# A Mamba, attention and expert layer on one core: first unit over three PSUM banks, shares gathered with rows, work moved between engines

## The chip, the cores and the metric

One Trainium2 chip, one core. The metric is the device time of the whole program in microseconds (us), the median of three runs.

## The reference, cut to what matters

x has 8 sequences of 256 tokens with 256 channels (2048 tokens, all fp32). Three blocks follow each other, each with a residual and a LayerNorm behind it.

```python
x = layernorm(x + attn_ref(x))            # two Mamba layers, then a LayerNorm with weights
x = layernorm(x + xattn_ref(x, ctx, ctx)) # cross attention, 16 query heads on 4 key heads of 16
x = layernorm(x + ffn_ref(x))             # 8 experts, top 2
# Mamba layer: xc, z = split(h @ in_w.T); xc = silu(conv4(xc) + cb)
#   dt, B, C = split(xc @ xp_w.T); dt = softplus(dt @ dtp_w.T + dtp_b); A = -exp(A_log)
#   h[t] = exp(dt*A) * h[t-1] + dt*xc*B[t];  y[t] = sum_n h[t,n]*C[t,n] + xc*D
#   x = x + (y * silu(z)) @ out_w.T       # 512 channels, 16 states
# experts: mask = top-2 shares (rows 0 to 7 also get column sums); xin = mask*x
#   final = sum_e mask[e] * (gelu(xin @ w1[e] + b1[e]) @ w2[e] + b2[e])
```

## The kernel before, in words

All instructions of an engine stand in one list and wait on semaphores; the order is written by hand.

**Mamba (`mamba`).** Eight units (two layers, four segments of 512 tokens), each of 32 steps: 16 states for each of two halves q of the 512 channels. In step i ScalarE makes the decays dA (`decays`, L407, PSUM, two buffers), GpSimd the inputs dBu = du * B (`inputs`, L523, three buffers; it waits until the scan three steps back is done), VectorE the scan (L271) and the product hC = h * C (L280), and TensorE adds hC to Y by a product with the identity (`add`, L638, twice two passes). The row of C comes from TensorE (`row_c`, L624) into the PSUM bank Cp, for the next step, once the product before it is done. In TensorE's list a step is: row of C for step i+1, what the table `AT` puts in this step, add of step i. The rows of B go through DRAM: SP stores them (`store_rows`), and reads groups of four back, broadcast to 128 partitions (`b_group`, ring of two).

Beside the steps of unit u the next unit v is prepared, placed by `AT`: transposes, in_proj, conv (four taps as products with diagonal matrices), silu, x_proj, dt_proj, and a softplus whose correction, masking, minus, plus and dt_x run on VectorE (L243, L249) and GpSimd (L500, L506, L512). All its products go through the one PSUM bank W; each waits until the last was read (`w_free` and `use`). Unit 0 has nobody to hide behind: it is prepared in turn before the first scan. In step 1 VectorE does scan, gate of the last unit's second half (L264), hC, masked (L249); in step 17 the gate of the first half; in step 21 `statistics` of the unit after next.

**Attention (`cross`).** Eight batches, software-pipelined over 16 head-steps (b, h). VectorE takes maxima of scores (L969), TensorE makes scores (L1311) and keyed scores (L1331), ScalarE exponents (L1168). For batch e = b + 3 GpSimd rotates queries and keys from h = 6 (`rotate`, L837 to L848); then VectorE splits keys into bf16 parts at h = 12 (`k_parts`, `k_last`, L934 to L957) and copies v (L939), `q_rest` stands at h = 13 (L946), `q_last` at 15 (L962). GpSimd's weigh and add_bias of batch p = b - 1 stand at h = 12 (L1075, L1079), VectorE's `add_up` of p, which waits for both, at h = 14 (L909). TensorE's turn_k waits for the logits' bias (L1043, VectorE, h = 13).

**Experts (`moe`).** Each of 4096 (token, choice) pairs gets a cell in up to 39 slots of 128 rows. One-hot matrices at_cell and at_row (32 of 128 x 128, L1797) give by 32 products the token of each cell (`index`, L1656), and by 32 more, with share_of (L1813) in three bf16 parts, its share (`rank`, L1661). GpSimd gathers rows of tokens by indirect DMA (L1924, ring of six), VectorE scales them (L1842), TensorE transposes and multiplies (L1592, L1604, L1615), VectorE scales again (L1856), GpSimd scatters (L1929). At the end SP loads the two results of each token in four chunks, VectorE and GpSimd add, GpSimd takes the power for the deviation (L1957), ScalarE normalises (L1743), SP stores.

## Time and profile before

| | us |
|---|---|
| median of three runs | 1538.51 |
| lowest, highest | 1537.35, 1551.87 |
| profiled execution, its own time | 1539.82 |
| its span, first to last instruction | 1538.0 |
| VectorE, TensorE, GpSimd, ScalarE busy | 1283.0, 1231.2, 973.4, 867.7 |
| first scan starts | 83.66 |
| Mamba ends, attention ends (about) | 1086, 1373 |
| last scatter issued | 1505.5 |

Busy time counts instructions of an engine, not how fast it works in them; durations of rows in a timeline are those of a merged run of equal instructions (x4 is four of them), and what stands in brackets is the idle time before the first and what ended it. DVE is VectorE, ACT ScalarE, PE TensorE, POOL GpSimd.

### The profile page before, as it was taken

What the parts mean: (1) busy time and instruction counts of PE and PEld (TensorE: products, weight loads), DVE (VectorE), ACT (ScalarE), POOL (GpSimd) and SP (SyncE); (2) the same over time, 40 slices, a digit from 0 to 9 for tenths busy, and PEclk for the clock granted to TensorE, in tenths of its full rate; (3) what the DMA queues carried; (4) which work ended last, traced back from release to release, by engine and by line L of the source; (5) the groups of instructions that cost most, each with busy time, mean ns of one, the idle gap of its engine ahead of it and who ended that gap; (6) DMA issues with size and microseconds to landing.
All of it is one profiled execution on the core that took longest, in us unless ns stands there. A gap on an engine that the chain in (4) does not pass through costs nothing. (4 is left out here: it accounts for less than half of the span.)

```text
span 1538.0 us, 15502 instructions
## 1 busy us (share of the span) xinstructions
PE 1231.2 (80%) x4736; PEld 636.5 (41%) x4736; DVE 1283.0 (83%) x1538; ACT 867.7 (56%) x1434; POOL 973.4 (63%) x641
## 2 busy tenths in 40 slices
PE   5479879979988988998998998767358778847990
PEld 2134334344443433433434444323245455426880
DVE  2189999999998999999999999999468887566764
ACT  2564855665577575475566667532138777733452
POOL 0196796687697678669668768764344643225775
PEclk9679989999999999999999999999668988966995
DMA  4112112121112112211212121210610000001335
GB/s 137 55 55 82 56 55 82 56 82 65 73 55 99 65 56 82 82 56 55 82 56 82 55 83 55 82 67 15 230 64 17 15 16 16 17 14 49 94 94 173
DMA packets 28713, 104.94 MB, mean 68 GB/s; under 512 B 5229, under 2 KB 12663, under 8 KB 19800
## 3 DMA queue, kind: packets, MB, share of 16 engines
q1 hardware_dynamic: 24888, 94.65, 17.4%
q0 software_dynamic: 3744, 9.31, 2.1%
q8 instruction: 38, 0.62, 0.2%
q14 instruction: 43, 0.35, 0.1%
HBM read 95.10 MB, written 9.57 MB: 68 GB/s over the span
## 5 line engine op out<-in xcount | busy, mean ns | idle before, releaser
L523 POOL TENSOR_TENSOR dBu<-du,brow 128x1024 f32<-128x1024 f32 x256 | 609.2, 2387 | 176.8 <-DVE h L271 176.7
L271 DVE TENSOR_TENSOR_SCAN h<-dA,dBu 128x1024 f32<-128x1024 f32 x256 | 584.3, 2282 | 19.6 <-ACT dA L407 11.9
L638 PE MATMUL Y<-hC,ident 128*128 128x512 f32 x1024 | 500.7, 612 | 13.6 <-DVE yz L264 12.1
L407 ACT ACTIVATE dA<-dt,nega 128x510 f32<-128x510 f32 x512 | 329.9, 679 | 152.9 <-DVE h L271 151.7
L280 DVE TENSOR_TENSOR hC<-h,Cp 128x1024 f32<-128x1024 f32 x256 | 312.4, 1220 | 20.5 <-PE Cp L624 13.1
L638 PEld LDWEIGHTS Y<-hC,ident 128*128 128x128 f32 x1024 | 196.7, 196 | 241.6 <-issue 235.5
L624 PE MATMUL Cp<-bc,pick 96*128 96x512 bf16 x256 | 100.0, 391 | 112.3 <-DVE hC L280 111.6
L577 PE MATMUL W<-hT,inw 128*128 128x512 f32 x256 | 124.4, 609 | 4.8 <-ACT cv L342 2.6
L587 PE MATMUL W<-xp,tapw 128*128 128x512 f32 (+3 forms) x256 | 118.3, 590 | 2.9 <-ACT xp L336 2.9
L624 PEld LDWEIGHTS Cp<-bc,pick 96*128 96x128 bf16 x256 | 25.0, 98 | 230.3 <-DVE hC L280 186.8
L969 DVE TENSOR_REDUCE at_top<-ap_scores 128x2 f32<-128x512 f32 x128 | 86.4, 683 | 31.1 <-PE ap_scores L1311 30.9
L1068 POOL TENSOR_SCALAR at_vare<-at_mv 128x2 f32<-128x2 f32 x32 | 7.6, 237 | 125.8 <-DVE at_mv L897 125.8
L342 ACT ACTIVATE cv<-W,chan,unit 128x512 f32<-128x512 f32 x32 | 24.9, 777 | 105.9 <-PE W L587 105.9
L1168 ACT ACTIVATE at_prob<-ap_keyed 128x512 f32<-128x512 f32 x128 | 74.7, 592 | 8.0 <-PE ap_keyed L1331 7.8
L587 PEld LDWEIGHTS W<-xp,tapw 128*128 128x128 f32 x256 | 48.2, 189 | 60.0 <-issue 54.1
L577 PEld LDWEIGHTS W<-hT,inw 128*128 128x128 f32 x256 | 48.9, 194 | 56.3 <-issue 48.8
L614 PE MATMUL W<-outw,yz 128*128 128x256 f32 x256 | 68.2, 416 | 2.2 <-DVE yz L264 1.3
L1331 PE MATMUL ap_keyed<-at_qT,at_kT 99*128 99x256 bf16 x256 | 53.3, 297 | 12.9 <-ACT at_prob L1168 12.3
L1311 PE MATMUL ap_scores<-at_kT,at_qT 96*128 96x256 bf16 x256 | 54.7, 298 | 10.5 <-DVE at_top L969 3.4
L1924 POOL DMA_INDIRECT mo_got<-mo_tokens,mo_source x39 | 43.6, 1117 | 30.8 <-DVE mo_source L1805 19.2
L243 DVE SCALAR_TENSOR_TENSOR soft<-cv,soft 128x1024 f32<-128x1024 f32 x16 | 20.4, 1283 | 50.4 <-ACT cv L392 50.4
L614 PEld LDWEIGHTS W<-outw,yz 128*128 128x128 f32 x256 | 53.0, 208 | 15.9 <-issue 5.7
(244 smaller groups left out, 1781.8 us busy)
## 6 DMA issues: line engine op xcount, KB each, us to landing
brow<-bc_rows SPq DMA_DIRECT2D x64, 1024.0 KB, 4.7
mo_w<-in_w SPq DMA_DIRECT2D x2, 2048.0 KB
at_rope<-in_rope SPq DMA_DIRECT2D x1, 2240.0 KB, 14.5
inw<-in_inw SPq DMA_DIRECT2D x2, 1024.0 KB, 6.7
at_ctxT<-in_ctxT SPq DMA_DIRECT2D x8, 256.0 KB, 2.7
mo_tokens<-x SPq DMA_DIRECT2D x8, 256.0 KB, 2.1
att<-mo_results SPq DMA_DIRECT2D x4, 512.0 KB, 6.9
mo_second<-mo_results SPq DMA_DIRECT2D x4, 512.0 KB, 7.8
```

Source lines behind the costliest of these rows:

```text
L271: dve.tensor_tensor_scan(flat(h[:, g % 2]), flat(dA[g % 2][:]), flat(dBu[:, g % 3]), 0.0, ALU.mult, ALU.add).then_inc(S["scan_done"], 1)
L280: dve.tensor_tensor(hC[:, g % 2], h[:, g % 2], Cp[:].unsqueeze(1).broadcast_to([P, HM, SEG]), ALU.mult).then_inc(S["hc_v"], 1)
L407: ins = act.activation(first(dA[g % 2][:, m, :]), first(dt[:, slot(u, q), m, :]), ACT.Exp, scale=nega[:, layer(u), q * HM + m, n:n + 1])
L523: pool.tensor_tensor(dBu[:, g % 3], du[:, q], brow[:, g % (RING * GROUP)].unsqueeze(1).broadcast_to([P, HM, SEG]), ALU.mult).then_inc(S["d ...
L577: ins = pe.matmul(W[:], inw[:, k, m * P:(m + 1) * P], hT[:, k, :], start=(k == 0), stop=(k == KD - 1))
L587: ins = pe.matmul(batches(W[:])[:, :, late:], tapw[:, TAPS - 1 - late, m], batches(xp[:, m % 2])[:, :, 0:SEQ - late], start=(late == 0), s ...
L614: ins = pe.matmul(W[:, part * DM:(part + 1) * DM], yz[:, slot(u, m // HM), m % HM, j * P:(j + 1) * P], outw[layer(u)][:, m, :], start=(m = ...
L624: pe.matmul(Cp[:], pick[:, i % DS, :], bc[:, u % 2, :], start=True, stop=True).then_inc(S["c_ready"], 1)
L638: ins = pe.matmul(Y[:, m], ident[:], hC[:, g % 2, m], start=(i % DS == 0), stop=(i % DS == DS - 1))
L969: dve.tensor_reduce(top[:, v % 2, :, g], SC[g % 2][:], AX.X, ALU.max, negate=True).then_inc(S["top"], 1)
L1168: act.activation(prob[:, h % (2 * QUAD)], ST_[h % 2][:], ACT.Exp).then_inc(S["prob"], 1)
L1311: ins = pe.matmul(SC[g % 2][:, j], qT[0:PR, v % 2, g, j * P:(j + 1) * P], kT[0:PR, v % 2, g // GRP, :], start=True, stop=True)
```

## The change

- Unit 0's products rotate over the banks W, Y[0], Y[1] (`bank`, `opened`), in an order with in_proj one tile ahead of conv; the first logarithm follows the first plus-one; correction, minus, masked, plus and dt_x of its first half stand on VectorE.
- In the steps 1, 17, 19 and 21 of each unit (`POOLED`) the product hC is GpSimd's (`output`), two steps late in its list, with a C row read from DRAM (`c_row`, rows of C are stored too). TensorE makes no row of C for them. h has three buffers.
- For batches 1 to 7 `k_parts` (h = 11), `k_last` (12) and `q_last` (15) stand on GpSimd, the copy of v at h = 8 on VectorE.
- The tokens table gets four more columns (two expert numbers, two shares; `tag`), stored in one DMA that the gathers wait for. `weigh` picks a row's share with three small operations per pair of slots. share_of and its 32 products are gone.
- 14 of the 32 at_row come from ScalarE: absolute distance, then Relu(1 - distance).
- The end goes by spans of 3, 5, 5 and 3 tiles. SP loads first results, ScalarE's queue second ones. GpSimd adds whole spans but the first; the deviation is a square root on ScalarE and a reciprocal on VectorE, and shifts(c - 1) stand inside combine(c).

```diff
+        POOLED = (1, 17, 19, 21)
-        h = sb("h", [P, 2, HM, SEG])
+        h = sb("h", [P, 3, HM, SEG])
+        FIRST = (0, 1, 2, 4, 3, 6, 5, 8, 7, 9, 10, 11, 12, 13, 14)
+        def bank(v, n):
+            return (W[:], Y[:, 0], Y[:, 1])[n % 3] if v == 0 else W[:]
+        def opened(eng, v, n):
+            after(eng, "w_free", n - 2 if v == 0 else n)
...
+            def c_row(v, i):
+                c = products(v * HS + i, True)
+                after(sp, "hc_p", c - CRING + 1)
+                k, n = divmod(DS + i % DS, GROUP)
+                sp.dma_start(crow[:, c % CRING, :],
+                             rows[v % 2, k:k + 1, n * SEG:(n + 1) * SEG].broadcast_to([P, SEG])).then_inc(S[f"c_in{c % CRING}"], 16)
...
                     b_group(v, k)
+                    for i in range(k * GROUP, (k + 1) * GROUP):
+                        if by_pool(i):
+                            c_row(v, i)
...
+                if by_pool(i):
+                    return
                 dve.wait_ge(S["scan_done"], g + 1)
-                dve.wait_ge(S["c_ready"], g + 1)
+                dve.wait_ge(S["c_ready"], products(g, False) + 1)
...
+            dve.tensor_tensor(first, first, soft[:, chans(0)], ALU.subtract).then_inc(S["minus"], 1)
             masked(0, 0)
...
+            dve.tensor_tensor(first, first, lnu[:, chans(0)], ALU.add).then_inc(S["dtd"], 1)
...
+            dve.tensor_tensor(du[:, 0], first, xc[:, slot(0, 0)], ALU.mult).then_inc(S["dud"], 1)
+            correction(0, 1)
...
+            def output(u, i):
+                g = u * HS + i
+                c = products(g, True)
+                pool.wait_ge(S[f"c_in{c % CRING}"], 16 * (c // CRING + 1))
+                pool.wait_ge(S["scan_done"], g + 1)
+                after(pool, "y_done", g - 1)
+                pool.tensor_tensor(hC[:, g % 2], h[:, g % 3], crow[:, c % CRING].unsqueeze(1).broadcast_to([P, HM, SEG]),
+                                   ALU.mult).then_inc(S["hc_p"], 1)
...
-            minus(0, 0)
-            plus(0, 0)
-            dt_x(0, 0)
                 for i in range(HS):
                     inputs(u, i)
+                    if i >= 2 and by_pool(i - 2):
+                        output(u, i - 2)
...
                     if i + 1 < HS:
-                        row_c(u, i + 1)
+                        if not by_pool(i + 1):
+                            row_c(u, i + 1)
...
+                n = turned_to(b, h, 11)
+                if n:
+                    k_parts(pool, n, S["own_p"], own_p)
...
+    SPANS = ((0, 3), (3, 8), (8, 13), (13, 16))
+    ROWS_ACT, ROWS_FIRST = 14, 4
...
+            sp.wait_ge(S["tagged"], 1)
+            sp.dma_start(tokens[:, DM:].rearrange("(t p) c -> p t c", p=P), tag[:]).then_inc(S["kept"], 16)
...
+                for g in range(first, end):
+                    ins = act.activation(far[:, g - ROWS_DVE], lane[:], ACT.Abs, scale=-1.0, bias=row[:].rearrange("p k t -> p (k t)")[:, g:g + 1])
...
+                act.activation(at_row[:, first:end], far[:, first - ROWS_DVE:end - ROWS_DVE], ACT.Relu, scale=-1.0, bias=one[:, 0:1]).then_inc(S["by_act"], 1)
...
+                act.activation(vare[:, at], mv[:, at, 1], ACT.Sqrt, bias=eps[:, 0:1]).then_inc(S["root"], 1)
+            root(0)
+            for c, (t0, t1) in enumerate(SPANS):
+                if c + 1 < len(SPANS):
+                    root(c + 1)
                 act.wait_ge(S["shift"], c + 1)
...
+                do(dve.tensor_tensor(out, got[:, a:a + w, DM:DM + TOP],
+                                     whose[:, 2 * j:2 * j + w].unsqueeze(2).broadcast_to([P, w, TOP]), ALU.is_equal))
+                do(dve.tensor_tensor(out, out, got[:, a:a + w, DM + TOP:], ALU.mult))
+                do(dve.tensor_reduce(share[:, 2 * j:2 * j + w], out, AX.X, ALU.add))
...
+            pool.wait_ge(S["kept"], 16)
             pool.wait_ge(S["sources"], 1)
```

## Rows read from the trace of the kernel before

**Rows 1.** Windows: stretch, its us, busy us per engine, TensorE's granted clock, DMA.

```profile
60.00:80.00 20.00, 3.98 (x5) 0.60 (x3) 4.51 (x3) 12.57 (x13) 6.81 (x3) 0.50 0.07 28
...
83.66:1086.40 1002.74, 886.64 (x2231) 394.71 (x2231) 959.18 (x633) 594.14 (x861) 740.54 (x340) 0.97 0.19 67
...
1418.70:1506.50 87.80, 82.43 (x538) 72.20 (x537) 55.66 (x126) 40.28 (x137) 66.88 (x66) 1.00 0.30 89
```

**Rows 2.** Groups of 83.66 to 1086 us: busy, mean ns | idle before, releaser.

```profile
L523 POOL TENSOR_TENSOR dBu<-du,brow 128x1024 f32<-128x1024 f32 x255 | 606.9, 2388 | 176.7 <-DVE h L271 176.7
...
L280 DVE TENSOR_TENSOR hC<-h,Cp 128x1024 f32<-128x1024 f32 x256 | 312.4, 1220 | 20.5 <-PE Cp L624 13.1
```

**Rows 3.** Timeline of the start: start us, us, engine, line, operation.

```profile
38.11 1.98 PE L577 MATMUL W<-hT,inw 128*128 128x512 f32 x4 [0.87 <-ACT cv L342]
...
40.78 3.68 PE L587 MATMUL W<-xp,tapw 128*128 128x512 f32 x8 [0.69 <-ACT xp L336]
...
44.50 0.78 ACT L342 ACTIVATE cv<-W,chan,unit 128x512 f32<-128x512 f32 x1 [3.77 <-PE W L587]
...
53.40 1.12 PE L604 MATMUL W<-low,dtw 16*128 16x512 f32 x2 [0.69 <-ACT low L376]
...
65.42 0.68 ACT L383 ACTIVATE dt<-W,chan 128x512 f32<-128x512 f32 x1
...
74.08 2.15 DVE L249 SCALAR_TENSOR_TENSOR lnu<-cv,lnu 128x1024 f32<-128x1024 f32 x1 [1.14 <-ACT lnu L396]
76.38 2.34 POOL L506 TENSOR_TENSOR dt<-dt,lnu 128x1024 f32<-128x1024 f32 x1 [1.23 <-DVE lnu L249]
...
83.66 2.29 DVE L271 TENSOR_TENSOR_SCAN h<-dA,dBu 128x1024 f32<-128x1024 f32 x1 [7.43 <-POOL dBu L523]
```

**Rows 4.** Timeline of step 1 of one unit, GpSimd and VectorE.

```profile
336.90 4.66 POOL L523 TENSOR_TENSOR dBu<-du,brow 128x1024 f32<-128x1024 f32 x2
...
340.79 1.86 DVE L249 SCALAR_TENSOR_TENSOR lnu<-cv,lnu 128x1024 f32<-128x1024 f32 x1
```

**Rows 5.** Timeline of steps 16 to 22 of the same unit.

```profile
397.73 3.58 PE L587 MATMUL W<-xp,tapw 128*128 128x512 f32 x8
...
403.33 1.22 DVE L280 TENSOR_TENSOR hC<-h,Cp 128x1024 f32<-128x1024 f32 x1 [1.07 <-PE Cp L624]
...
406.93 2.52 ACT L407 ACTIVATE dA<-dt,nega 128x510 f32<-128x510 f32 x4
...
417.18 2.28 DVE L271 TENSOR_TENSOR_SCAN h<-dA,dBu 128x1024 f32<-128x1024 f32 x1
```

**Rows 6.** Timeline of the attention, two batches.

```profile
1200.90 1.59 POOL L848 TENSOR_TENSOR at_rot<-at_rot,at_qkv 128x640 f32<-128x640 f32 x1
...
1203.48 1.43 DVE L954 CAST at_kp<-at_rest 128x128 bf16<-128x128 f32 x2
...
1208.68 0.68 DVE L909 TENSOR_TENSOR x<-att,x 128x512 f32<-128x512 f32 x1
...
1237.19 0.63 PE L1281 MATMUL ap_work<-at_identb,at_kp 128*96 128x128 bf16 x4 [2.72 <-DVE mo_lg L1043]
```

**Rows 7.** Timeline of the routing and the first expert step.

```profile
1385.50 5.29 DVE L1797 TENSOR_SCALAR mo_at_row<-mo_lane,mo_row 128x128 bf16<-128x128 bf16 x32
...
1393.75 4.18 DVE L1813 TENSOR_TENSOR mo_share_of<-mo_at_cell,mo_wpart 128x1248 bf16<-128x1248 bf16 x3
1394.12 5.04 POOL L1924 DMA_INDIRECT mo_got<-mo_tokens,mo_source  x1 [0.30 <-issue]
...
1401.58 0.20 DVE L1824 TENSOR_TENSOR mo_share<-mo_share,mo_rank 128x39 f32<-128x39 f32 x1
...
1404.82 3.78 PE L1604 MATMUL mo_h<-mo_xT,mo_w1t 128*128 128x128 f32 x16 [0.79 <-DVE mo_xT L1849]
...
1418.69 1.02 POOL L1929 DMA_INDIRECT mo_results<-mo_back,mo_target  x1 [6.47 <-DVE mo_back L1856]
```

**Rows 8.** Timeline of the end, ScalarE.

```profile
1529.97 4.04 ACT L1743 ACTIVATE x<-x,mo_shift,mo_rstd 128x256 f32<-128x256 f32 x8 [1.69 <-DVE mo_shift L1912]
```

More of the change, by code:

```diff
@@ L113, in mamba @@
         S = {n: ctx.enter_context(nc.semaphore(n)) for n in """pow x_in x_rest small_in w_in inw_in start diag own_v ve scaled xn_ready
-            w_full w_free xp_ready cv_ready tap_diag units xc_ready zs_ready rows_out b_in0 b_in1 parts
-            expn one corr lnu_ready masked minus dtd dud expd dbud scan_done hc_v c_ready y_init y_done yzd""".split()}
+            w_full w_free xp_ready cv_ready tap_diag units xc_ready zs_ready rows_out b_in0 b_in1 c_in0 c_in1 parts
+            expn one corr lnu_ready masked minus dtd dud expd dbud scan_done hc_v hc_p c_ready y_init y_done yzd""".split()}
         LW, LB = 0, 1
@@ L140, in use_out, with products, product_done @@
             return first_use(at) + M + (PREP if at + 1 < UNITS else 0) + (OUT if u == UNITS - 1 else 0) + w
+        by_pool = lambda g: g % HS in POOLED
+        def products(g, pool):
+            halves = [i for i in range(HS) if by_pool(i) == pool]
+            return (g // HS) * len(halves) + sum(i < g % HS for i in halves)
+        def product_done(eng, g):
+            if g >= 0:
+                eng.wait_ge(S["hc_p" if by_pool(g) else "hc_v"], products(g, by_pool(g)) + 1)
         def after(eng, name, value):
@@ L289, in _ @@
             statistics(1)
-            for q in range(2):
-                correction(0, q)
-            masked(0, 0)
+            correction(0, 0)
+            first = dt[:, slot(0, 0)]
+            dve.wait_ge(S["corr"], 1)
+            dve.wait_ge(S["w_free"], use(0, DT + HM - 1) + 1)
+            dve.tensor_tensor(first, first, soft[:, chans(0)], ALU.subtract).then_inc(S["minus"], 1)
+            masked(0, 0)
+            dve.wait_ge(S["minus"], 1)
+            dve.wait_ge(S["masked"], 1)
+            dve.tensor_tensor(first, first, lnu[:, chans(0)], ALU.add).then_inc(S["dtd"], 1)
+            dve.wait_ge(S["dtd"], 1)
+            dve.wait_ge(S["xc_ready"], M)
+            dve.tensor_tensor(du[:, 0], first, xc[:, slot(0, 0)], ALU.mult).then_inc(S["dud"], 1)
+            correction(0, 1)
             for u in range(UNITS):
@@ L428, in _ @@
                 plus_one(0, q)
-            for q in range(2):
                 logs(0, q)
@@ L1047, in _ @@
                 n = turned_to(b, h, 15)
-                if n is not None:
-                    q_last(n)
+                if n == 0:
+                    q_last(dve, n)
                 for early in range(2):
@@ L1118, in _ @@
                     add_bias(1, x, p, "p_")
+                n = turned_to(b, h, 15)
+                if n:
+                    q_last(pool, n)
         @block.scalar
@@ L1535, in moe @@
         shift = sb("shift", [P, TILES])
-        half = sb("half", [P, CT])
+        eps = sb("eps", [P, 1])
         rank = pb("rank")
@@ L1544, in moe @@
         CS = OP[0][0:EXP, 0:TOP]
-        S = {n: ctx.enter_context(nc.semaphore("m_" + n)) for n in """own router_exp picked ranked masks
-            cells own_cells shares_of rows sources targets shares experts few
-            masks_turned masks_copied done scaled x_turned x_copied w1_ready w2_ready hidden gelu product back means variance both rstd shift normed stored""".split()}
-        loads = [ctx.enter_context(nc.semaphore(f"m_back{c}")) for c in range(CHUNKS)]
+        S = {n: ctx.enter_context(nc.semaphore("m_" + n)) for n in """own by_act picked ranked masks
+            cells rows sources tagged kept experts few
+            masks_turned masks_copied done scaled x_turned x_copied w1_ready w2_ready hidden gelu product back means root eps both shift normed stored""".split()}
+        loads = [ctx.enter_context(nc.semaphore(f"m_back{c}")) for c in range(len(SPANS))]
         block = ctx.enter_context(nc.Block())
```

305 lines of the change are left out of this document (162 added, 143 removed).

## The prediction, made before the change was run

> **What bounds the kernel now.** I read the stretches first, then the groups of the scan stage, then single pieces of the timeline. The stage of the Mamba units (83.7 to 1086.4 us) is 1002.7 of 1538.0 us; VectorE is busy for 959.2 of it, TensorE for 886.6, GpSimd for 740.5, at a granted clock of 0.97 [rows 1]. A step is one scan (2.29 us) [rows 3] and one product hC (1.22 us), 256 of each, so 898 us of VectorE; what it waits for in front of the products is TensorE's row of C, 13.1 us in all. GpSimd makes 256 dBu of 2.39 us and idles 176.7 us before them [rows 2]. So VectorE is first and TensorE close behind, and the question at each place is which of them is late. Ahead of the stage stands a serial start of 83.7 us [rows 3]; behind it 264 us of attention, where VectorE, TensorE and ScalarE wait for each other in turn, then the experts. Their loop runs from 1418.7 to 1506.5: 66 GpSimd instructions (indirect DMAs) in 87.8 us, one every 1.33, GpSimd without a pause worth the name and TensorE busy 82.4 [rows 1].
>
> All terms are in us of the profiled execution (span 1538.0, its own time 1539.8, which is 1.3 above the median of 1538.5).
>
> **First unit over three banks: -7.** Today a tile of the first unit takes 7.2 (in_proj starts at 38.11, cv ends at 45.28), because TensorE's 1.98 and 3.68 wait for two copies in turn [rows 3]. With three banks TensorE runs back to back at 5.2 to 5.7 a tile: 3 x 2.0, about 0.9 at the two transposes and 0.4 at the first tile. Both ends: -5 and -8. The silu and x_proj behind it don't change.
>
> **dt of the first unit: -5.** 53.40 to 66.10 is 12.7 for four tiles, product and two reads in turn [rows 3]. With three banks ScalarE is the limit: four pairs of 0.6 to 0.7 each, 5.3, plus the first product, 1.1, and 1.3 more at the half clock (0.50 from 60 to 80 us) that the products meet today [rows 1]: 7.7. Ends: -4 and -6.5.
>
> **Logarithms and the dt chain on VectorE: -5.** The first logarithm comes before the second plus-one: -1.1. Behind it masked (2.15, side by side with GpSimd's minus), plus (2.34), dt_x and dBu (2.3 each on GpSimd) lead from 74.08 to the scan at 83.66, 9.6 [rows 3]. On VectorE, with GpSimd idle, I put masked, plus and dt_x at 1.2 each (the product's 1.22) [rows 2], then one dBu: 6.0. So -3.6. In the first unit GpSimd then catches up by 0.5 only. Sum of the start: -17; cover behind it: the broadcast of B lands long before.
>
> **32 products on GpSimd: -11, not -39.** Removed from VectorE are 32 x 1.22 = 39.0 [rows 2]. Added to GpSimd are 32 of about 2.36, 9.4 per unit of some 117, against 22 of idle time. I walked one unit.
> Step 1: masked follows the gate. It starts at 340.79 and takes 1.86, and GpSimd's two dBu end at 336.90 + 4.66 = 341.56, so it ran only for the last 1.09: it had waited for GpSimd [rows 4]. The new product takes exactly the slot of the second dBu (both wait for scan 1). VectorE arrives 1.1 earlier and waits 1.1 longer: gain 0 in all eight units.
> By the Trainium skill (SBUF - State Buffer, section Who interferes with whom) a VectorE instruction with two SBUF inputs is blocked for the whole of a GpSimd instruction that reads SBUF; the trace agrees by the 1.86 for 1.09. Without the rule step 1 would give 8 x 1.2 more, 1487 instead of 1497.
> Steps 17, 19, 21: from step 6 to 21 TensorE has no gap. A step there is row of C 0.2, extra work 1.7, sum 1.7, so 3.65 against VectorE's 3.46; step 16 with both convolution parts holds 3.58 of extra, and hC(18) waits 1.07 for its row [rows 5]. Moving products takes only rows of C from TensorE, 0.2 each. Scan 20 waits in addition for the decays behind silu (dA at 406.93, 1.3 each), which hang on that convolution [rows 5]. So 17 and 19 together give 0.2. Scan 21 loses its product and TensorE has slack by then: scan 22, now at 417.18, comes 1.0 earlier [rows 5]. 1.2 per unit for seven units, 8.4. The last unit prepares nothing: 19 and 21 pay 1.2 each, 17 lies behind the gate: 2.4. GpSimd in steps 17 to 22 needs 9 x 2.36 = 21.2 where VectorE needs 17.5; its lead of two dBu (two steps, 6.9) pays the 3.7. What is queued behind a product that waits is the next dBu, and SP's C rows stand ahead of a B group with 12 us to spare (it lands in about 5). Ends: -36 (all but a few paid in full) and +10 (dBu late in each unit).
>
> **Key parts and q_last on GpSimd: -9.** Seven batches lose about 3.3 of VectorE each. The casts pay for GpSimd: 1.43 for two that need 0.36 [rows 6]. But the new chain is one queue: rotation ends at 1200.90 + 1.59 = 1202.5, key parts about 2.3 (casts and subtractions of 128 columns, 0.25 to 0.45 each), the power 1.0, weigh and bias 2.6, so 1208.4, and add_up, now at 1208.68, can't start before [rows 6]. The first kind of batch so gains only what follows (0.7 from q_last and up to 0.9 of a wait for scores), 1.6 at most. Where TensorE waits 2.72 for the logits' bias queued behind the casts [rows 6], 2 or so. 7 x 1.3 = 9. Ends: 0 less 2 (the queue paces, power late) and -20.
>
> **Shares with rows: -4.** Gone are three share_of (4.18) and the gather beside them that took 5.04 instead of 1.0 [rows 7]. New order: index done, sources at 1392.3, two gathers to 1395.1, landing 3.1 after issue, weigh 3 x 0.2 (as the share operations, 0.20) [rows 7], two scalings, transposes, copy: up(0) at 1400.1 instead of 1404.82. The first scatter (1418.69) and the loop paced by GpSimd move by the same -4.7 [rows 7, 1]. The 0.6 of each pair fits in the 5.2 to 5.3 of a step, except for the last two, in the tail: +0.8. The tags are 2048 rows of 16 bytes, written from 1377.4 on; GpSimd waits for them. A store of 256 rows landed in 2.1; at 0.03 to 0.09 per row and engine, 128 each, they take 6 to 14 where 14.9 are free: 0, at worst +2.
> **One-hot rows: 0.** 32 at_row end at 1390.79 [rows 7]. ScalarE from 1382.7: 14 short ones at 0.3, Relu of 512 and 1280 columns (0.68 for 512) [rows 3], place_of 1.4: 8.1, so 1390.8. Ends -1 and +1.
> **End in spans: 0.** All loads issue together as before; GpSimd now adds five tiles in about 3.0 for the second span, and VectorE waits for it, which eats the ops it saves. ScalarE still normalises eight tiles after the last moments, 4.04 [rows 8], as root(3) stands ahead of span 2. Ends -2 and +2.
>
> Sum: -17 - 0.5 - 11 - 9 - 4 = -41.5; 1538.5 - 41.5 = 1497.
>
> **Rivals.** (B) VectorE alone sets the pace: 28 more us from the products, 1469. For it: VectorE is busy 96%; against: TensorE's unbroken stretch. Chance 0.15. (C) Both moves to GpSimd pay nothing, since its queue delivers add_up and dBu just as late: 1497 + 11 + 9 = 1517. For it: the 1208.4 against 1208.68; against: 176.7 of idle time. 0.2. (D) The other side: GpSimd paces the scan, because a product stands ahead of each dBu that the next scan needs. Place: steps 17 to 22 of each unit. It starts once the lead is under 3.7, and the kernel is slower than before if a product then costs over 0.94 net (30 us of other gains over 32). If all cost their 2.36: 1497 + 11 + 75 = 1583. Against: 0.7 of idle before a dBu on average, 1.0 outside the crowded steps. 0.03. (E) The change doesn't shorten the start, because the scan then waits for B rows or weights: 1514. 0.05.
> Forecast 0.57: its own range 1486 to 1508. With B's and C's near sides: 1479 to 1514. About 1% (15 us) is what a measurement can tell from no change. Faster by over 1% (under 1523): 0.94; within: 0.03; slower: 0.03.
>
> **What would show it.** First scan near 66.5. Masked in step 1 ends as late after scan 1 as now. hC(18) waits about as long or longer for its row; scan 22 comes 1 earlier; units 1.2 shorter. add_up waits for GpSimd's bias. Second gather near 1.0, first up 4.7 nearer to the index. Wrong, if unit periods shrink by over 3, if VectorE waits for dBu, or if GpSimd's first gather waits for the tags.

## The result and the profile after the change

The changed kernel takes 1518.63 us (median of five runs, 1516.3 to 1524.55) against 1538.51. The ratio is 0.9854 with a 95% interval of 0.9827 to 0.9882, so it is 1.2 to 1.7% faster. The forecast was 1497 with a range of 1479 to 1514: the sign is right, the gain is about half of the 41.5 us that were forecast (19.9 by the medians, 22.5 by the ratio) and the time lies outside the range. The profiled execution took 1524.55 (span 1522.5), the longest of the five. The times of the kernel before scatter too: on the chips of the experiments its medians were 1542.8 to 1547.2. So the stages are compared in the profiles, and the totals by ratio.

Windows of the changed kernel: the Mamba stage from the first scan to the end of the last, and the expert loop from the first to the last scatter (columns as in [rows 1]).

```profile
65.62:1054.80 989.18, 877.89 (x2159) 388.69 (x2159) 924.75 (x597) 594.94 (x861) 819.23 (x372) 0.96 0.21 76
...
1397.20:1488.00 90.80, 84.20 (x538) 73.69 (x537) 62.41 (x173) 40.31 (x137) 65.28 (x66) 0.98 0.30 87
```

Groups of the page of the changed kernel, the scan stage's (line, engine, operation, count | busy, mean ns of one | idle before and what ended it):

```profile
L574 POOL TENSOR_TENSOR dBu<-du,brow 128x1024 f32<-128x1024 f32 x256 | 614.3, 2413 | 115.3 <-DVE h L308 102.2
...
L319 DVE TENSOR_TENSOR hC<-h,Cp 128x1024 f32<-128x1024 f32 x224 | 273.4, 1221 | 36.0 <-PE Cp L688 29.7
...
L583 POOL TENSOR_TENSOR hC<-h,crow 128x1024 f32<-128x1024 f32 x32 | 76.3, 2386 | 27.0 <-DVE h L308 27.0
```

Against [rows 2] VectorE has 32 products less, 39 us, and waits 16.6 us more for TensorE's rows of C (29.7, was 13.1). The product costs 2.39 on GpSimd, as assumed.

The span cut at events that both kernels have (each is a difference of two starts in the timelines; the last column is what the forecast's term was):

| stretch | before | changed | difference | forecast |
|---|---|---|---|---|
| start to first scan | 83.66 | 65.62 | -18.0 | -17 |
| first to last scan | 986.60 | 986.91 | +0.3 | -11.5 |
| last scan to last add_up | 294.56 | 296.44 | +1.9 | -9 |
| to the first gather | 27.78 | 28.13 | +0.35 | 0 |
| to the first scatter | 26.09 | 20.11 | -6.0 | -4.7 |
| to the last scatter | 86.81 | 90.65 | +3.8 | +0.8 |
| to the end | 32.50 | 34.64 | +2.1 | 0 |
| span | 1538.0 | 1522.5 | -15.5 | -41.5 |

Timeline of the start of the changed kernel, ScalarE, VectorE and GpSimd (it answers to [rows 3]):

```profile
36.94 0.78 ACT L391 ACTIVATE cv<-W,chan,unit 128x512 f32<-128x512 f32 x1 [2.64 <-PE W L650]
...
50.77 0.73 ACT L433 ACTIVATE dt<-Y,chan 128x512 f32<-128x512 f32 x1
...
58.38 1.22 DVE L286 SCALAR_TENSOR_TENSOR lnu<-cv,lnu 128x1024 f32<-128x1024 f32 x1
59.70 1.23 DVE L337 TENSOR_TENSOR dt<-dt,lnu 128x1024 f32<-128x1024 f32 x1
...
62.27 7.87 POOL L574 TENSOR_TENSOR dBu<-du,brow 128x1024 f32<-128x1024 f32 x3 [12.98 <-DVE du L340]
...
65.62 2.29 DVE L308 TENSOR_TENSOR_SCAN h<-dA,dBu 128x1024 f32<-128x1024 f32 x1 [2.30 <-POOL dBu L574]
```

The chain is the one that was forecast: masked, plus and dt_x at 1.22 to 1.23 each, one dBu, then the scan, at 65.6 where 66.5 was said. The first dBu took 3.25 instead of 2.35, side by side with VectorE's correction of the second half. (In the other profiles of kernels with this start the first scan is at 63.3 to 67.8.)

The crowded steps of unit 2, VectorE (answers to [rows 5]):

```profile
387.32 1.22 DVE L319 TENSOR_TENSOR hC<-h,Cp 128x1024 f32<-128x1024 f32 x1 [1.98 <-PE Cp L688]
...
392.25 2.29 DVE L308 TENSOR_TENSOR_SCAN h<-dA,dBu 128x1024 f32<-128x1024 f32 x1 [1.51 <-ACT dA L457]
...
400.49 2.28 DVE L308 TENSOR_TENSOR_SCAN h<-dA,dBu 128x1024 f32<-128x1024 f32 x1
```

hC(18) waits 1.98 for its row instead of 1.07, scan 20 waits for decays behind silu, and scan 22 comes 0.9 us earlier after scan 16 than before: both are the forecast's signs. From scan to scan the three products give 1.13 at step 17, take 0.91 back at 18 and give 0.67 at 21, in each of the units 0 to 5.

Attention of the changed kernel: GpSimd's key parts and bias of the second batch and q_rest beside them, add_up of the first batch, and TensorE in the second (answers to [rows 6]):

```profile
1216.11 0.53 POOL L932 CAST at_kp<-at_rest 128x128 bf16<-128x128 f32 x2
...
1218.34 1.44 POOL L1147 TENSOR_TENSOR x<-x,at_wb 128x512 f32<-128x512 f32 x1
...
1217.20 2.86 DVE L1030 TENSOR_TENSOR at_rest<-at_rot,at_qp 128x256 f32<-128x256 f32 x2
...
1192.61 1.07 DVE L1003 TENSOR_TENSOR x<-att,x 128x512 f32<-128x512 f32 x1 [1.94 <-POOL x L1147]
...
1220.99 0.63 PE L1362 MATMUL ap_work<-at_identb,at_kp 128*96 128x128 bf16 x4 [2.95 <-DVE mo_lg L1115]
```

q_rest of the same batch in the kernel before:

```profile
1235.52 0.75 DVE L946 TENSOR_TENSOR at_rest<-at_rot,at_qp 128x256 f32<-128x256 f32 x2
```

The casts are gone from VectorE, but q_rest, the two subtractions behind them, now takes 2.86 where it took 0.75: it runs beside GpSimd's casts, weigh and bias, and ends 0.3 us after the last of these. Behind it stands the logits' bias, and TensorE waits 2.95 for that, as it waited 2.72 before.

VectorE's groups in 200 us of the attention (1100 to 1300), changed kernel:

```profile
L1037 DVE TENSOR_REDUCE at_top<-ap_scores 128x2 f32<-128x512 f32 x115 | 77.5, 683 | 37.1 <-PE ap_scores L1392 36.6
...
L996 DVE SCALAR_TENSOR_TENSOR at_shift<-at_mv,at_rstd 128x2 f32<-128x2 f32 x21 | 10.2, 484 | 5.7 <-POOL at_rstd L1143 5.7
L1030 DVE TENSOR_TENSOR at_rest<-at_rot,at_qp 128x256 f32<-128x256 f32 x14 | 9.4, 711 | 0.4 <-ACT at_qp L1223 0.4
```

The same groups of the kernel before, the same 200 us of work (1118 to 1318):

```profile
L969 DVE TENSOR_REDUCE at_top<-ap_scores 128x2 f32<-128x512 f32 x117 | 79.2, 683 | 27.0 <-PE ap_scores L1311 26.8
...
L902 DVE SCALAR_TENSOR_TENSOR at_shift<-at_mv,at_rstd 128x2 f32<-128x2 f32 x21 | 9.3, 443 | 2.8 <-POOL at_rstd L1071 2.8
...
L946 DVE TENSOR_TENSOR at_rest<-at_rot,at_qp 128x256 f32<-128x256 f32 x14 | 5.2, 416 | 0.0
```

VectorE now waits 9.8 us more for TensorE's scores and 2.9 more for GpSimd's deviations, and q_rest takes 4.2 more. Two batches hold most of these 4.2 (2.86 and 1.47 for a q_rest, 0.75 to 0.84 in the others). VectorE is busy for 142.4 us of this stretch, 157.2 before.

Experts and end of the changed kernel: gathers, first product, the wait in the tail, and the end (answers to [rows 7, 8]):

```profile
1377.10 1.22 POOL L2035 DMA_INDIRECT mo_got<-mo_tokens,mo_source  x1 [19.55 <-DVE mo_source L1912]
1378.62 0.96 POOL L2035 DMA_INDIRECT mo_got<-mo_tokens,mo_source  x1 [0.30 <-issue]
...
1384.40 3.50 PE L1689 MATMUL mo_h<-mo_xT,mo_w1t 128*128 128x128 f32 x16 [0.78 <-DVE mo_xT L1958]
...
1469.87 0.16 DVE L1941 TENSOR_TENSOR mo_mine<-mo_got,mo_whose 128x4 f32<-128x4 f32 x1 [4.42 <-DMA mo_got<-mo_tokens,mo_source]
...
1499.58 2.87 POOL L2060 TENSOR_TENSOR att<-att,mo_second 128x1280 f32<-128x1280 f32 x1 [10.73 <-DMA mo_second<-mo_results]
...
1502.49 1.49 DVE L2011 TENSOR_TENSOR x<-x,att 128x1280 f32<-128x1280 f32 x1 [4.20 <-POOL att L2060]
...
1503.32 3.39 POOL L2060 TENSOR_TENSOR att<-att,mo_second 128x1280 f32<-128x1280 f32 x1 [0.87 <-DMA mo_second<-mo_results]
...
1504.22 2.51 DVE L2025 SCALAR_TENSOR_TENSOR mo_shift<-mo_mv,mo_rstd 128x3 f32<-128x3 f32 x1
```

The second gather takes 0.96 instead of 5.04 with share_of gone, and the first product comes 7.3 us after the first gather (was 12.2): 4.9 nearer, where 4.7 was forecast. The first scatter comes 6.0 nearer; of that, 3.8 is lost in the loop and 2.1 at the end. In the end VectorE makes the shift of the first span, three numbers per partition, in 2.51 us where the later ones take 0.16 to 0.17: it ends with GpSimd's add of the third span (1503.32 + 3.39 = 1506.71).

### The profile page after: what moved, and what is told of

Same layout as the page of the kernel before. It is cut to its first block and busy times, and to the rows that moved or that the text cites. A ratio compares the mean times of both kernels' runs of the same rounds, so it can differ in the third digit from the quotient of the medians.

```text
span 1522.5 us, 15540 instructions
## 1 busy us (share of the span) xinstructions
PE 1226.2 (81%) x4672; PEld 635.5 (42%) x4672; DVE 1243.7 (82%) x1484; ACT 876.5 (58%) x1455; POOL 1059.8 (70%) x724
## 5 line engine op out<-in xcount | busy, mean ns | idle before, releaser
L702 PE MATMUL Y<-hC,ident 128*128 128x512 f32 x1024 | 508.8, 621 | 46.8 <-DVE yz L301 25.5
L319 DVE TENSOR_TENSOR hC<-h,Cp 128x1024 f32<-128x1024 f32 x224 | 273.4, 1221 | 36.0 <-PE Cp L688 29.7
L688 PE MATMUL Cp<-bc,pick 96*128 96x512 bf16 x224 | 89.1, 398 | 69.1 <-DVE hC L319 68.5
L639 PE MATMUL W<-hT,inw 128*128 128x512 f32 x244 | 120.1, 615 | 4.4 <-ACT hT L377 2.8
L650 PE MATMUL W<-xp,tapw 128*128 128x512 f32 (+1 forms) x240 | 110.8, 589 | 0.0
L583 POOL TENSOR_TENSOR hC<-h,crow 128x1024 f32<-128x1024 f32 x32 | 76.3, 2386 | 27.0 <-DVE h L308 27.0
L2035 POOL DMA_INDIRECT mo_got<-mo_tokens,mo_source x39 | 38.9, 998 | 31.1 <-DVE mo_source L1912 19.6
```

Of the source, the lines that this page charges most:

```text
L319: dve.tensor_tensor(hC[:, g % 2], h[:, g % 3], Cp[:].unsqueeze(1).broadcast_to([P, HM, SEG]), ALU.mult).then_inc(S["hc_v"], 1)
L583: pool.tensor_tensor(hC[:, g % 2], h[:, g % 3], crow[:, c % CRING].unsqueeze(1).broadcast_to([P, HM, SEG]), ALU.mult).then_inc(S["hc_p"], 1)
L639: ins = pe.matmul(to, inw[:, k, m * P:(m + 1) * P], hT[:, k, :], start=(k == 0), stop=(k == KD - 1))
L650: ins = pe.matmul(batches(bank(v, use(v, IX + 2 * m + 1)))[:, :, late:], tapw[:, TAPS - 1 - late, m], batches(xp[:, m % 2])[:, :, 0:SEQ - ...
L688: pe.matmul(Cp[:], pick[:, i % DS, :], bc[:, u % 2, :], start=True, stop=True).then_inc(S["c_ready"], 1)
L702: ins = pe.matmul(Y[:, m], ident[:], hC[:, g % 2, m], start=(i % DS == 0), stop=(i % DS == DS - 1))
```

## The experiments

All are edits of the changed kernel unless said otherwise. Stretches are those of the table above. A "half clock" of the last column is a fall of the granted clock to 0.5 that begins in step 23 of a unit, lasts some 7 us or more, and makes the scans of steps 24 to 27 come later; what one costs is read from the periods of the scans there. Shorter or later falls near these steps stand in every profile, "none" included, and cost the scans of units 0 to 6 at most some 0.4 us each: in the kernel before the mean granted clock is 0.52 from 192.8 to 202.5 us, behind scan 27 of unit 0, and unit 0 is none the longer.

| kernel | median us, ratio [interval] | first scan | scans | to last add_up | loop | end | half clocks (cost) |
|---|---|---|---|---|---|---|---|
| before | 1538.5 | 83.66 | 986.60 | 294.56 | 86.81 | 32.50 | none |
| changed | 1518.6, 0.985 [0.983, 0.988] | 65.62 | 986.91 | 296.44 | 90.65 | 34.64 | two (6.9) |
| a1_keys_back | 1520.8, 0.985 [0.979, 0.991] | 67.74 | 984.68 | 295.35 | 87.66 | 34.61 | one (1.6) |
| a2_no_pooled | 1529.0, 0.991 [0.988, 0.995] | 65.70 | 986.71 | 296.73 | 87.99 | 34.64 | none |
| a3_end_back | 1516.6, 0.983 [0.978, 0.989] | 63.92 | 984.59 | 295.27 | 88.14 | 32.40 | one (1.6) |
| a4_after_again | 1519.1, 0.985 [0.979, 0.991] | 63.27 | 983.90 | 296.36 | 87.38 | 34.72 | one (3.6) |
| b1_no_step1 | 1518.8, 0.983 [0.980, 0.987] | 65.82 | 983.43 | 296.48 | 88.06 | 34.78 | one (4.1) |
| b2_other_steps | 1513.0, 0.980 [0.976, 0.984] | 65.76 | 978.34 | 294.60 | 88.29 | 34.68 | two (3.3) |
| b3_no_pooled_again | 1531.0, 0.990 [0.985, 0.995] | 67.78 | 994.39 | 296.71 | 87.80 | 34.71 | two (7.9) |
| b4_before_again | 1546.3, 1.000 [0.997, 1.002] | 83.72 | 995.35 | 294.99 | 86.77 | 32.49 | three (9.8) |
| c1_late_steps | 1556.5, 1.008 [1.006, 1.011] | 65.89 | 1021.23 | 296.34 | 88.14 | 34.65 | in each unit |
| c2_together | 1512.5, 0.979 [0.975, 0.984] | 63.35 | 978.29 | 295.08 | 87.41 | 32.59 | one (4.2) |
| c3_k_last_late | 1519.0, 0.985 [0.980, 0.991] | 66.05 | 983.75 | 292.78 | 87.63 | 34.79 | one (3.6) |
| c4_q_last_only | 1520.7, 0.985 [0.980, 0.990] | 63.35 | 987.45 | 296.22 | 87.40 | 34.73 | two (7.3) |
| d1_best | 1509.3, 0.977 [0.974, 0.980] | 65.89 | 978.37 | 291.06 | 87.53 | 32.37 | two (3.3) |
| d2_k_last_late_again | 1517.6, 0.982 [0.978, 0.985] | 65.76 | 986.97 | 292.78 | 90.88 | 34.65 | two (6.9) |

**a1_keys_back: key parts, v and q_last on VectorE again.**

```diff
-                n = turned_to(b, h, 11)
-                if n:
-                    k_parts(pool, n, S["own_p"], own_p)
...
-                if n:
-                    k_last(pool, n, S["own_p"], own_p)
...
+                if n is not None:
+                    v_rows(n)
+                    k_parts(dve, n, S["own_v"], own_v)
+                    k_last(dve, n, S["own_v"], own_v)
```

> The changed kernel, but the key parts, the copy of v and q_last of all batches stand on VectorE again, as before. Measure: from the start of the last scan to the last add_up, 296.4 us in the changed kernel and 294.6 in the kernel before. Theory P (the port): the moved operations pay nothing, because the VectorE operations beside them (q_rest 2.86 instead of 0.75 us, the next shift 1.22) wait for GpSimd, and add_up stands behind GpSimd's bias. Then this stretch is 293 to 296 us and the time is within 3 us of the changed kernel. Rival K (the clock): the move did pay its 9 us, and a half clock of TensorE early in the attention (1164 to 1172 us) and other disturbances took it back. Then the stretch is 303 us or more and the time 5 to 9 us above the changed kernel.

Measured: 295.35 for the stretch and 1520.8 us. The move of some 21 us of VectorE work (the groups L934, L941, L954, L957 and L962 in the 200 us shown; 23 by the forecast's 3.3 a batch) is worth nothing, within the bounds of theory P; the rival, a gain hidden by the clock, would have needed 303. The time can't tell the two kernels apart.

**a2_no_pooled and b3_no_pooled_again: no product on GpSimd.** The same kernel twice.

```diff
-        POOLED = (1, 17, 19, 21)
+        POOLED = ()
```

> The changed kernel with no product on GpSimd (POOLED empty); all 256 rows of C come from TensorE again. Measure: from first to last scan, 986.6 us before, 986.9 in the changed kernel. Theory P: the products gave 0.9 us in each of seven units and 2.1 in the last, 8.4 in all, and took it back by a half clock at steps 24 to 28 of units 1 and 4 (3.3 and 2.9 us), which follows from the TensorE idle time that a missing row and a moved product leave in step 22, and by a late row of C in the first steps of units 0 and 1 (0.4 to 0.6 each). Then the stretch is 986 to 988 us, there is no half clock at steps 24 to 28, and the period of scan 17 to 23 is 0.9 us longer in each unit. Rival K: the half clocks have nothing to do with the products and come again at the same places: the stretch is 992 us or more and the time 6 to 9 us above the changed kernel.

> The kernel of a2 once more (no product on GpSimd), since its profile was of its shortest run (1521.95 against a median of 1528.95) and showed only 2.8 us more in the scans than the changed kernel's best profile, where the medians are 10 us apart. If the products are worth 10 us, a profile of a usual run shows where: theory R: TensorE, with 32 rows more and VectorE with 32 products more, pays more for each half clock that falls into the crowded steps; first to last scan is 992 us or more in a run of 1528. Rival: the 7 us lie outside the scans (start, attention, experts), as the runs draw them, and the scans take 986 to 988 again.

Measured: the scans take 986.71 without a half clock, as expected of theory P, but the median is 1529, 10 us above the changed kernel. The profile of a2 was that of its shortest run. That of b3 is of a usual one (span 1529.6) and has 994.39, with two half clocks at steps 25 and 26, in units 0 and 2. So the half clocks don't follow from the products, as theory P had it: they come with and without them, in other units from run to run. The time of b3 is in the scans, as theory R had it, but not by its mechanism: a half clock of the same length costs the same with products on GpSimd as without (4.1 to 4.2 us for nearly 14 us at 0.5 in b1, c2 and c4; 4.1 and 3.8 in b3). With the half clocks taken out the scans take 986.5 and 986.7 without products. With them they take 980.0 to 980.3 in five profiles (changed kernel: 986.9 - 6.9; a4: 983.9 - 3.6) and 983 in two, a1 and a3, which have some 2.8 more at steps 2 and 3 of units 0 and 1, where the granted clock is low too (0.54 at 80.2 to 83.6 us of a1, 0.50 at 199.3 to 206). So the products are worth some 6 us. The medians say 10 to 12; why they say more is open.

**b4_before_again: the kernel before.**

> The kernel before once more, for a second profile: its runs go from 1535 to 1552 us. If theory R holds, a run of 1545 shows its extra time in the scans, at steps where the granted clock is half (first to last scan 990 us or more, where the profile shown had 986.6). If not, the extra lies in the start, the attention or the expert loop.

Measured: 995.35 in the scans, as expected of theory R. Windows of this execution around step 24 of unit 0, where the earlier profile of the same kernel has a clock of 1.00 throughout (columns as in [rows 1]):

```profile
160.00:168.00 8.00, 8.00 (x21) 3.18 (x19) 7.90 (x10) 3.81 (x7) 2.82 (x2) 1.00 0.13 22
168.00:178.00 10.00, 8.33 (x16) 2.41 (x14) 9.86 (x12) 6.97 (x10) 9.14 (x8) 0.82 0.22 92
178.00:186.00 8.00, 8.00 (x10) 2.61 (x10) 6.23 (x4) 3.98 (x7) 7.03 (x4) 0.50 0.29 104
```

**a3_end_back: the end of the kernel before** (four chunks, all loads on SP, half a chunk added by GpSimd, power on GpSimd).

```diff
-            for c, (t0, t1) in enumerate(SPANS):
-                sp.dma_start(att[:, t0:t1], results[t0 * P:t1 * P].rearrange("(t p) d -> p t d", p=P)).then_inc(loads[c], 16)
+            for c in range(CHUNKS):
+                for k, to in enumerate((att, second)):
+                    src = results[k * TOK + c * CT * P:k * TOK + (c + 1) * CT * P].rearrange("(t p) d -> p t d", p=P)
+                    sp.dma_start(to[:, c * CT:(c + 1) * CT], src).then_inc(loads[c], 16)
...
```

> The changed kernel with the end as before: four chunks of four tiles, all loads on SP, GpSimd adds half a chunk and takes the power. Measure: from the issue of the last scatter to the end of the span, 32.5 us before and 34.6 in the changed kernel. Theory P: the spans cost 2.1 us, since the load of five tiles lands 10.5 us after its issue and GpSimd's add of 1280 columns (2.9 us) stands behind it before VectorE goes on. Then 32.5 us here (32.2 to 32.9) and 2 us less time than the changed kernel. Rival: the difference is one of landing times in that one execution; then 34 us or more here too, or no difference in the time.

Measured: 32.40, and a ratio of 0.983 where the changed kernel has 0.985. Over all profiles the end takes 32.4 to 32.6 with chunks (five profiles) and 34.6 to 34.8 with spans (eleven): the spans cost 2.2 us. Theory P's cause, the 1280 columns behind a late load, fits the rows above (GpSimd starts at 1499.58, VectorE waits 4.20 for it). So does another, which fits the size better: the first shift takes 2.51 beside GpSimd's add in all eleven profiles with spans, and at most 0.41 in the five with chunks, and VectorE's chain to the end hangs on it. Neither was tried by itself.

**a4_after_again: the changed kernel once more.**

> The changed kernel itself once more, beside the other three. If the half clocks at steps 24 to 28 of units 1 and 4 and the late gather in the tail of the expert loop (landing 5.4 us after its issue) belong to the change, they are there again: first to last scan 986 to 988 us, first to last scatter 90 us or more. If they were of that one execution, the stretches are 980 to 982 and 87 us. The ratio to the kernel before should be 0.985 to 0.988.

Measured: ratio 0.985; scans of 983.90, between the two forecasts, with one half clock, in unit 4 (980.3 without it), and a loop of 87.38. The late gather of the first profile (4.42 us of waiting in the tail) came in one more of the 13 other profiles of kernels with this loop, d2_k_last_late_again (90.88); the others have 87.4 to 88.3. d2's wait is 4.70. So the loop costs 0.6 to 1.5 more than before, by weigh in the tail, and the rest was of that execution.

**b1_no_step1: the product of step 1 on VectorE.**

```diff
-        POOLED = (1, 17, 19, 21)
+        POOLED = (17, 19, 21)
```

> The changed kernel with the products of the steps 17, 19 and 21 on GpSimd and that of step 1 on VectorE. Measure: scan to scan in units 0 and 1. Theory Q (queue): in step 1 the product comes last in GpSimd's queue, behind the dBu of step 3 and in the start behind minus, and the row of C for step 3 stands behind it in TensorE's list; with it the first two units have 1.2 to 1.5 us of waiting for a row at step 3 and 1.3 at step 6. Then without it the first steps of units 0 and 1 are as in the kernel before (nothing at steps 3 and 6, nothing gained at step 1), the stretch from first to last scan is 0.6 to 3 us shorter than with it (983 to 984 where no other half clock falls in), and the time is within 3 us of the changed kernel. Rival: the backlog at step 3 comes from the changed order of the first unit; then it is there without the product too.

Measured: 983.43, 977.2 without the half clock (4.1) and a wait of 2.15 in unit 7, where the granted clock is 0.50 as well (1019.2 to 1022.2 us); nothing at steps 3 and 6. Theory Q stands, at the far end of its 0.6 to 3 us: step 1 doesn't pay 0, it costs some 3 us (980.1 - 977.2). Its 983 to 984 without a half clock were 6 too many. The first steps of the changed kernel show how (unit 0; GpSimd, TensorE, VectorE):

```profile
75.69 2.35 POOL L583 TENSOR_TENSOR hC<-h,crow 128x1024 f32<-128x1024 f32 x1
...
78.09 1.99 PE L702 MATMUL Y<-hC,ident 128*128 128x512 f32 x4 [2.92 <-POOL hC L583]
79.92 0.38 PE L688 MATMUL Cp<-bc,pick 96*128 96x512 bf16 x1
...
80.39 1.22 DVE L319 TENSOR_TENSOR hC<-h,Cp 128x1024 f32<-128x1024 f32 x1 [1.21 <-PE Cp L688]
```

GpSimd has a minus and a dBu ahead of the product; TensorE waits 2.92 for it, and the row of C for a later step, which stands behind this add in its list, comes late for VectorE.

From scan to scan, units 0 and 1 gain 2.3 at step 1 (the product, and a masked that is 1.0 shorter) and give back 2.9 and 2.6 by step 6: 0.9 us of the 3. In each of the seven profiles with this product two later units, 3 or 4 and 6, also lose 0.8 to 1.2 each by step 6. TensorE waits 2.9 to 3.0 us for the product at step 1 of the units 1 to 7 alike, and in just these two and unit 1 the granted clock falls to 0.5 at the end of that wait; it falls there in none of them in b1. That the wait brings on the fall is argued, not shown. The last unit gains 2.1 with the product of step 1 and 2.8 without.

**b2_other_steps: products of the steps 9, 12 and 21.**

```diff
-        POOLED = (1, 17, 19, 21)
+        POOLED = (9, 12, 21)
```

> The changed kernel with the products of the steps 9, 12 and 21 on GpSimd. In the steps 7 to 13 a step takes 3.46 us, VectorE's own scan and product, while in 16 to 19 TensorE sets the pace. Theory T (TensorE sets the pace from step 14 on): the products of 9 and 12 each pay up to 1.23 us only until TensorE, whose steps there take 3.65, is late: the lead goes into waiting for rows of C, and from step 14 on nothing is left; units are 0.9 us shorter as in the changed kernel, plus or minus 0.5, or up to 0.4 more for the two rows of C saved. The last unit, in which TensorE has less to do, gains 1.2 for each, 3.7 in all. First to last scan 983 to 986. Rival V (VectorE sets the pace there): 2.4 us more per unit, first to last scan 970 or less, and the time 12 us or more below the changed kernel.

Measured: 978.34 (975.0 without half clocks), 1513.0 us. Step 9 gives 1.23 and 0.60 goes back at 10 and 11; step 12 gives 1.22 and 1.37 goes back at 13. Theory T stands in its mechanism: what VectorE gains ahead of the crowded steps, it waits for rows of C; a unit is some 1.2 us shorter than without products, and in the last unit all three pay their 1.2. Its 983 to 986 for the scans was missed by 5 us: it started from the changed kernel's 986.9, in which step 1's 3 us and two half clocks stand. The 6 us against the changed kernel are mostly the missing product of step 1 and a smaller half clock; its attention (294.60) was 1.8 shorter too.

**c1_late_steps: products of the steps 9, 21, 23 and 28.**

```diff
-        POOLED = (1, 17, 19, 21)
+        POOLED = (9, 21, 23, 28)
```

> The changed kernel with the products of the steps 9, 21, 23 and 28 on GpSimd. From step 22 on VectorE sets the pace (3.45 us a step) and TensorE has slack, so here a product pays its 1.23 us, if GpSimd delivers. But GpSimd has the scale (1.2), two splits (3.5), minus, plus and dt_x (7.1) beside the dBu in the steps 23 to 30, and its lead is two dBu. Theory G (GpSimd becomes the pace): 21, 23 and 28 gain less than 0.7 each, and VectorE waits for dBu at steps 25 to 31 or 0 to 2: units 0.5 to 4 us longer than with the products 9, 12 and 21 (123.1 us undisturbed), first to last scan 982 or more. Rival V (GpSimd has room): 1.23 for each of 21 and 23 and up to 1.23 for 28, units of 121 us or less, first to last scan 966 or less, and the time 8 us or more below b2_other_steps (1513).

Measured: 1556.5 us, ratio 1.008, scans 1021.23; units of 128 to 136 us. Worse than theory G, and in another way: not a dBu is late but the product itself. Timeline of unit 2, GpSimd, TensorE and VectorE:

```profile
416.31 2.33 POOL L583 TENSOR_TENSOR hC<-h,crow 128x1024 f32<-128x1024 f32 x1
...
416.43 2.29 DVE L308 TENSOR_TENSOR_SCAN h<-dA,dBu 128x1024 f32<-128x1024 f32 x1 [0.54 <-POOL dBu L574]
...
418.70 3.54 PE L702 MATMUL Y<-hC,ident 128*128 128x512 f32 x4 [5.16 <-POOL hC L583]
...
422.54 1.22 DVE L319 TENSOR_TENSOR hC<-h,Cp 128x1024 f32<-128x1024 f32 x1 [3.82 <-PE Cp L688]
```

The product of step 23 stands behind two splits and two dBu and starts as scan 25 begins; the rows of C for VectorE wait behind its add on TensorE, and VectorE waits 3.82. The scans take 35 us more than without any product (986.6), where the same number of products in other steps saves 6. That is slower than the kernel before, as the forecast's rival D had it, but not at its steps (17 to 22) and hardly by its late dBu (a wait of 0.54 in the rows). The mean granted clock is 0.79 to 0.89 in steps 24 to 27 of all units, and it has a part in the 35 us that wasn't separated: the add shown takes 3.54 where it takes 1.99 at the full clock.

**c3_k_last_late and d2_k_last_late_again: k_last behind weigh and add_bias on GpSimd.** The same kernel twice.

```diff
-                n = turned_to(b, h, 12)
-                if n:
-                    k_last(pool, n, S["own_p"], own_p)
                 if ok(p) and h == 12:
...
                     add_bias(1, x, p, "p_")
+                n = turned_to(b, h, 12)
+                if n:
+                    k_last(pool, n, S["own_p"], own_p)
```

> The changed kernel, but GpSimd's k_last stands behind weigh and add_bias of the batch, so that add_up is released 1.2 us earlier. Theory O (order of GpSimd's queue): add_up's wait for the bias (1.94 in one batch) and its port time were what kept the moved key parts from paying; then last scan to last add_up is 293 us or less, 3 to 8 under the 296.4 of the changed kernel. Theory T (TensorE's scores): VectorE is not the bound in a batch; what it saves it waits for scores (36.6 us of waiting in 200 us of attention, 27.1 with the key parts on VectorE), and its q_rest waits for GpSimd's port. Then 295 to 298 here, the key part's turn on TensorE being later by as much.

> The kernel of c3 once more. If the order on GpSimd is worth it, last scan to last add_up is 292 to 293.5 us again, with a first batch period of 26.9 where all kernels with k_last ahead of the bias show 28.75; the time is 2 to 4 us under the changed kernel's 1519. If it was a draw, the period is 28.75 and the stretch 296.

Measured: 292.78 both times, 3.6 under the changed kernel, and a first batch period of 26.91 both times. Timeline of c3_k_last_late, VectorE, add_up of the first batch:

```profile
1188.04 0.69 DVE L1003 TENSOR_TENSOR x<-att,x 128x512 f32<-128x512 f32 x1 [0.71 <-POOL x L1147]
```

add_up waits 0.71 instead of 1.94 and takes 0.69 instead of 1.07; the longest q_rest takes 1.88 and 1.32 in the two profiles instead of 2.86. Theory O stands for that part. (The 28.75 of the second expectation is not that of all kernels with k_last ahead: a3_end_back has 29.29.) Against the 295.0 of the kernels with the keys on VectorE the move now pays 2.2. In the medians (1519.0 and 1517.6) it can't be seen; the 2 to 4 us that were expected for d2 were 1.4.

**c4_q_last_only: only q_last on GpSimd** (key parts and v as in a1_keys_back).

```diff
-                if n is not None:
-                    q_last(dve, n)
+                if n == 0:
+                    q_last(dve, n)
...
+                if n:
+                    q_last(pool, n)
```

> The changed kernel with the key parts on VectorE and only q_last (two subtractions, 0.75 us on VectorE, 1.74 on GpSimd) on GpSimd. Theory T: nothing, last scan to last add_up 294.5 to 296, as with all of it on VectorE (295.35) and as before (294.6). Rival: q_last alone pays its 0.75 in seven batches, since it collides with nothing: 290 us or less.

Measured: 296.22, 0.2 above theory T's bounds; nothing gained, as it had it.

**c2_together and d1_best: the parts that paid.** c2: products 9, 12 and 21, keys on VectorE, old end. d1: products 9, 12 and 21, k_last behind the bias on GpSimd, old end. Both have this line, and the edits shown above for a3 and for a1 (c2) or c3 (d1):

```diff
-        POOLED = (1, 17, 19, 21)
+        POOLED = (9, 12, 21)
```

> The parts that paid, together: the changed kernel with the products 9, 12 and 21 on GpSimd, the key parts, v and q_last on VectorE and the end of the kernel before. If the parts add up: 6 us less than the changed kernel for the products (b2 1512.95 against 1519), 2.2 for the end (32.5 instead of 34.6 from the last scatter on), 0 to 1 for the keys, so 1509 to 1512 us and a ratio to the kernel before of 0.977 to 0.981. Rival: the gain of b2 lay partly in its attention (294.6 where the others show 296.4), a draw; then 1512 to 1515.

> The changed kernel with three edits: products of the steps 9, 12 and 21 on GpSimd, k_last behind weigh and add_bias on GpSimd, the end of the kernel before. If order and place are what the moved operations' pay hangs on, the parts add up: first to last scan 975 to 979 us, last scan to last add_up 291 to 293.5, from the last scatter to the end 32.5; 2 us less than c2_together (1512.5), so 1506 to 1511, a ratio to the kernel before of 0.974 to 0.979. Rival: the attention of c3_k_last_late (292.8) was a draw of its execution; then 294.5 to 296.5 there and 1512 or more.

Measured: 1512.5 (0.979) and 1509.3 (0.977, interval 0.974 to 0.980). The 1512.5 lies where the bounds of the sum and of its rival meet, so it doesn't tell them apart. In d1 each stretch is in its expected bounds: 978.37, 291.06, 32.37. It is faster than the kernel before by 2.0 to 2.6%, the best of all, and beats the changed kernel's ratio by 0.009.

## Why the prediction was right in sign and wrong in size

- **Start, -17: right as a sum.** -18.0, with the first scan at 65.6; other profiles spread by 4.5 us here. Its parts missed in opposite directions: up to the end of the last cv -7.6 (37.72 where 45.28 was; forecast -7), from there to the end of the last dt -7.0 (forecast -5), and from there to the scan -3.4 (forecast -5), since the chain from masked to the scan takes 7.2 and not 6.0, with a first dBu of 3.25. That they cancel is luck.
- **Products, -11: half wrong.** The steps 17, 19 and 21 behave as walked: TensorE's stream sets the pace, hC(18) waits longer, scan 22 comes 0.9 earlier (forecast 1.0), and the last unit 2.1 (forecast 2.4). Over the units these steps give 6 x 0.89 + 1.46 + 2.08 = 8.9 (in unit 6 0.5 of the 1.46 goes back at step 24). The step that failed is step 1, "gain 0 in all eight units". VectorE's side of it was right from unit 2 on: there masked ends 6.3 us after scan 1 starts, before and after, although it now takes 2.97 instead of 1.86; in units 0 and 1 it did gain 2.3. TensorE's side was left out: the row of C of step 3 stands behind the add of GpSimd's late product. Without the product of step 1 the scans would be 9.4 us shorter than with no product (986.6 - 977.2); with it they are 6.5 shorter, which is the net.
- **The profile's +0.3** in the scans is these 6.5 us against two half clocks (6.9). The forecast didn't reckon with them; the profile it was made from had none that cost time, and the second profile of the same kernel had three (9.8). They are no part of the change, but they make single profiles differ by as much as what was to be measured.
- **Attention, -9: wrong.** Measured is a loss of 1.1: 296.1 is the mean of the eight profiles with the keys on GpSimd in the changed kernel's order, 295.0 that of the four with them on VectorE. The forecast named add_up's wait for GpSimd's bias (it waits 1.94 in the first batch), and then still gave 1.3 a batch for what follows it; this is the step that failed. TensorE's wait for the logits' bias, where 2 us were to be saved, went from 2.72 to 2.95. Two things stand where the gain should be. VectorE isn't the bound: in the 200 us shown it is busy 14.8 us less and waits 9.8 more for scores and 2.9 more for deviations. And its two-input operations beside the new GpSimd work grow: q_rest by 4.2 in all, add_up to 1.07 to 1.18 from 0.68. The Trainium skill (SBUF - State Buffer, section Who interferes with whom) says the second: a VectorE instruction with two SBUF inputs contends with a GpSimd instruction that reads SBUF. The trace agrees: q_rest ended 0.3 after the last of GpSimd's. The forecast used that rule for masked and not for the operations that would stand beside the moved casts. The order on GpSimd is worth 3.6 of it, shown by two profiles. The other two causes are read from rows and were not tried one by one, and what would pay the rest was not found.
- **Shares, -4: right in place.** The first product came 4.9 nearer (forecast 4.7), the first scatter 6.0; the loop then cost 0.6 to 1.5 (forecast 0.8), and 3.8 in the profile with the late gather. The store of the tags, for which 6 to 14 us were reckoned, landed 4.3 us after its issue.
- **End in spans, 0: wrong by 2.2,** just beyond the bounds given. VectorE's wait for GpSimd's five tiles was named; that the bigger load lands late was not, nor that the first shift would stand beside GpSimd's next add (2.51 us for a shift of 0.17). The last of these alone has the size of the loss, but it wasn't tried by itself.
- **One-hot rows, 0: right** (+0.35 for the routing as a whole).

Without half clocks and the late gather the change is worth -18 - 6.5 + 1.1 + 0.35 - 5.3 + 1.1 + 2.2 = -25, and the ratio of 0.985 says -23 (1538.5 x 0.015). (The -5.3 is the mean of -6.0 and -4.5: b4_before_again has 24.60 to the first scatter where the first profile has 26.09.) The two terms that were 10 and 5 us off, attention and products, are the moves to GpSimd. Rival C, which gave them nothing, had 1517, the nearest number. That is luck: its mechanism, a queue of GpSimd that delivers just as late, holds for a part of the attention (3.6 us) and not for the products. These paid 6.5, and the losses of the attention (1.1) and the end (2.2) stand against that.

## What to carry to other kernels

Work moved to a second engine has two prices that busy times don't show: what each list has behind the moved result, and which two-input operations of the first engine now run beside it (q_rest 2.86 for 0.75, the shift 2.51 for 0.17). Walk all lists that wait for the result, not only the engine that is relieved; four products a unit saved 6 us of scans in some steps and cost 35 in others. Take two profiles before a term of 5 us is read from one.
